# Selecting attention: output projections spread over later cycles, scores re-timed, and a second count ahead of the marks

**Profile.** The page is one execution under the profiler, slowest core; times in us unless marked ns, Lnnn a source line. Parts: engine busy times, 40 slices in busy tenths (PEclk is TensorE's granted clock), DMA queues, the critical chain, the costliest instruction groups (busy, mean ns, idle before and its releaser), DMA issues. The chain is left out here.

```text
span 3109.9 us, 35952 instructions
## 1 busy us (share of the span) xinstructions
PE 2053.6 (66%) x9194; PEld 1198.8 (39%) x9194; DVE 1776.4 (57%) x6288; ACT 1322.6 (43%) x3567; POOL 1103.2 (35%) x1198
## 2 busy tenths in 40 slices
PE   3757742666667776606676566557487988888847
PEld 2536631333323332303333235345354545445335
DVE  4354447888768876767758623444355455554243
ACT  1121127777767875706847421111133333333311
POOL 0002204777647773723746820000133333233100
PEclk9857755555665556555565578668677878778768
DMA  2021121111111111101110200000222212121011
GB/s 73 0 95 56 62 59 32 33 33 41 38 47 33 37 36 52 32 0 33 40 44 18 71 21 4 14 8 34 71 70 63 69 57 72 47 70 59 12 21 54
DMA packets 106095, 132.98 MB, mean 43 GB/s; under 512 B 45480, under 2 KB 45608, under 8 KB 104976
## 3 DMA queue, kind: packets, MB, share of 16 engines
q1 hardware_dynamic: 105872, 130.61, 14.3%
HBM read 90.28 MB, written 40.24 MB: 42 GB/s over the span
## 5 line engine op out<-in xcount | busy, mean ns | idle before, releaser
L1955 ACT ACTIVATE at0l_sgn<-at0l_rest,at0l_state 128x256 bf16<-128x256 f32 (+2 forms) x648 | 390.3, 607 | 64.4 <-DVE at0l_state L2110 45.5
L1867 PE MATMUL at0l_turned<-at0l_q_stack,at0l_k_stack 50*128 50x512 f32 (+3 forms) x512 | 282.8, 552 | 178.7 <-DVEq L2283 108.2
L1219 DVE CUSTOM_DVE_ANT_0 at1l_s<-at1l_s,at1l_causal 128x128 f32<-128x128 f32 (+3 forms) x512 | 241.1, 516 | 164.0 <-PE at1l_s L981 158.8
L1955 ACT ACTIVATE at0l_sgn<-x,at0l_state 128x256 bf16<-128x256 f32 (+2 forms) x504 | 303.2, 606 | 37.1 <-DVE at0l_state L2110 28.2
L2018 POOL TENSOR_TENSOR at0l_below<-at0l_rest,at0l_above 128x256 f32<-128x256 f32 (+2 forms) x216 | 195.2, 912 | 311.3 <-DVE at0l_above L2142 311.0
L1848 PE MATMUL at0l_s<-at0l_k_new,at0l_q_new 48*128 48x128 f32 (+3 forms) x512 | 202.4, 586 | 148.8 <-DVE at0l_top L2065 132.0
L1113 ACT ACTIVATE at1l_prob<-at1l_turned 128x512 f32<-128x512 f32 (+1 forms) x384 | 180.9, 523 | 261.8 <-PE at1l_turned L995 259.8
L1969 ACT ACTIVATE at0l_prob<-at0l_turned 128x512 f32<-128x512 f32 (+1 forms) x384 | 183.6, 514 | 246.8 <-PE at0l_turned L1874 243.6
L2030 POOL TENSOR_SCALAR at0l_drop<-at0l_rest,at0l_thr 128x256 bf16<-128x256 f32 (+2 forms) x216 | 263.9, 1238 | 29.7 <-DVE at0l_thr L2169 29.7
L1867 PEld LDWEIGHTS at0l_turned<-at0l_q_stack,at0l_k_stack 50*128 50x128 f32 x512 | 129.3, 252 | 259.5 <-issue 220.6
L2018 POOL TENSOR_TENSOR at0l_below<-x,at0l_above 128x256 f32<-128x256 f32 (+1 forms) x168 | 151.6, 912 | 206.1 <-DVE at0l_above L2142 206.0
(11 more groups left out here) (596 smaller groups left out, 4624.9 us busy)
## 6 DMA issues: line engine op xcount, KB each, us to landing
at1l_qk_far<-at1l_roped SPq DMA_DIRECT2D x32, 512.0 KB, 2.9
at0l_q_new<-at_qk_far SPq DMA_DIRECT2D x192, 64.0 KB, 2.2
at0l_q_stack<-at_qk_far SPq DMA_DIRECT2D x192, 64.0 KB
at1l_q_stack<-at1l_qk_far SPq DMA_DIRECT2D x192, 64.0 KB, 2.2
at1l_k_stack<-at1l_qk_far SPq DMA_DIRECT2D x192, 64.0 KB, 2.2
at_qk_far<-at0p_roped SPq DMA_DIRECT2D x20, 512.0 KB, 2.8
at0l_k_new<-at_qk_far SPq DMA_DIRECT2D x192, 32.0 KB, 1.8
at0l_k_stack<-at_qk_far SPq DMA_DIRECT2D x192, 32.0 KB
```

Source lines behind the costliest of these rows:

```text
L1219: dve.tensor_tensor_reduce(s[k % 3][:, 0:w], s[k % 3][:, 0:w], causal[:, S - w:S], 1.0, 3 * NEG, ALU.add, ALU.max, top[:, p // 2 % 2, j, q ...
L1867: pe.matmul(bank[:, at:at + (TB - key) * P], k_st[row:row + ROWS, u % 2, key * P:(key + 1) * P], q_st[row:row + ROWS, 2 * (u % 2) + pair % ...
L1955: act.activation(sgn[:, n % 3, 0:w], kept_scores(g, h, t), ACT.Sign, scale=-1.0, bias=state[g % 2][:, MID, col:col + 1], accum_out=signs[: ...
```

**Old kernel.**

| | before |
|---|---|
| time, median of 3 (lowest to highest) | 3113.23 us (3111.66 to 3118.39) |
| the profiled execution: time, span | 3111.62 us, 3109.9 us |
| granted TensorE clock, mean | 0.683 |
| PE busy | 2053.6 us (66%) |
| VectorE (DVE) busy | 1776.4 us (57%) |
| ScalarE (ACT) busy | 1322.6 us (43%) |
| GpSimd (POOL) busy | 1103.2 us (35%) |

**Reference program.**

```python
qr, kr = apply_rope(q, cos, sin), apply_rope(k, cos, sin)      # k, v repeated 4 times
draft = einsum('bhqd,bhkd->bhqk', qr, kr) + causal
_, draft_indices = top_k(draft, 128)
mask = full(neg); mask[draft_indices] = 0                      # and causal
attn = softmax(einsum('bhqd,bhkd->bhqk', qr, kr) / sqrt(16) + mask)
out = einsum('bhqk,bhkd->bhqd', attn, v).reshape(B, Sq, D)
return out @ Wo.T
```

**Modification.** The steps of a batch's end are placed by `batch_done`. For the first three batches the heads are transposed and copied 8 ticks apart, and the projections, additions and writes follow 54 ticks apart, over some three cycles; the last batch keeps 5 ticks. `oT` has four places instead of two. Scores begin at tick -25 instead of -27, row maxima at -22 instead of -26, both every 2.1 ticks instead of 2.25, and the steps behind them move by some ticks. In the second count the wait for GpSimd's marks stands behind the counting instead of ahead of it, and three tiles share the drains that each tile had. The reload of x comes 80 ticks later.

```diff
+SPREAD = 54
-BEGIN, END = -27, CYCLE * (GROUPS - 1) + 224
+BEGIN, END = -27, CYCLE * (GROUPS - 1) + 240
+def batch_done(now, begin, apart, last_apart, count):
+    return [TB * b + n for b in range(B) for n in range(count)
+            if CYCLE * (4 * b + 3) + begin + n * (apart if b < B - 1 else last_apart) == now]
...
-        oT = st.sb("oT", [P, 2, KT, P])
+        oT = st.sb("oT", [P, TB, KT, P])
...
# SyncE
-                for g, _ in due(now, -3):
+                for g, _ in due(now, 1):
                     write_rows(2 * g)
-                for g, _ in due(now, 23):
+                for g, _ in due(now, 24):
                     write_rows(2 * g + 1)
-                for g, i in due(now, 120, 1, B - 1):
+                for g, i in due(now, 200, 1, B - 1):
                     if g == GROUPS - 2:
...
-                for g, n in due(now, 208, 5, TB):
-                    if g % 4 == 3 and g < GROUPS - 1:
-                        write_new(TB * (g // 4) + n)
-                    if g % 4 == 3 and n < 2:
-                        load_old(TB * (g // 4) + n + 2)
+                for n in batch_done(now, 216, SPREAD, 5, TB):
+                    if n < NT - TB:
+                        write_new(n)
+                    if n % TB < 2:
+                        load_old(n + 2)
...
# TensorE
-                for g, n in due(now, 198, 5, TB):
-                    if g % 4 == 3:
-                        turn_heads(TB * (g // 4) + n)
-                for g, n in due(now, 203, 5, TB):
-                    if g % 4 == 3:
-                        project_out(TB * (g // 4) + n)
+                for n in batch_done(now, 198, 8, 5, TB):
+                    turn_heads(n)
+                for n in batch_done(now, 206, SPREAD, 5, TB):
+                    project_out(n)
...
-                for g, tile in due(now, -27, 2.25, 4 * TB):
+                for g, tile in due(now, -25, 2.1, 4 * TB):
                     scores(g, tile)
-                for g, n in due(now, -7, 26, 2):
+                for g, n in due(now, -3, 23, 2):
                     turn_tops(2 * g + n)
...
# ScalarE
-                if n >= 2:
-                    act.wait_ge(wo_ready, n - 1)
-                copy(oT[:, n % 2, :, :], wide[:, :].rearrange("p (k c) -> p k c", k=KT))
+                if n >= TB:
+                    act.wait_ge(wo_ready, n - TB + 1)
+                copy(oT[:, n % TB, :, :], wide[:, :].rearrange("p (k c) -> p k c", k=KT))
...
-                for g, n in due(now, -4, 26, 2):
+                for g, n in due(now, 0, 23, 2):
                     move_tops(2 * g + n)
-                for g, n in due(now, 200, 5, TB):
-                    if g % 4 == 3:
-                        move_heads(TB * (g // 4) + n)
+                for n in batch_done(now, 200, 8, 5, TB):
+                    move_heads(n)
...
# VectorE, count_again and close_group
-                for tile in range(TILES):
-                    h, t = tile_of(tile)
-                    col, w = column(h, t), (t + 1) * P
-                    dve.tensor_scalar(above[:, 0, 0:w], kept_scores(g, h, t), state[g % 2][:, MID, col:col + 1], 0.0,
-                                      ALU.is_ge, ALU.add, accum_out=kept[:, col:col + 1])
+                for first in range(0, TILES, 3):
+                    three = [(n, *tile_of(first + n)) for n in range(3)]
+                    for n, h, t in three:
+                        dve.tensor_scalar(above[:, n, 0:(t + 1) * P], kept_scores(g, h, t),
+                                          state[g % 2][:, MID, column(h, t):column(h, t) + 1], 0.0,
+                                          ALU.is_ge, ALU.add, accum_out=kept[:, column(h, t):column(h, t) + 1])
                     dve.drain()
-                    dve.tensor_tensor(below[:, 0, 0:w], kept_scores(g, h, t), above[:, 0, 0:w], ALU.subtract)
+                    for n, h, t in three:
+                        dve.tensor_tensor(below[:, n, 0:(t + 1) * P], kept_scores(g, h, t), above[:, n, 0:(t + 1) * P],
+                                          ALU.subtract)
                     dve.drain()
-                    dve.max(next8[:, col, :], below[:, 0, 0:w])
+                    for n, h, t in three:
+                        dve.max(next8[:, column(h, t), :], below[:, n, 0:(t + 1) * P])
                     dve.drain()
+                dve.wait_ge(marked, TILES * (g + 1))
                 for n in range(11):
                     settle(g, n)
...
                 with dve.If(still_open):
-                    dve.wait_ge(marked, TILES * (g + 1))
                     count_again(g)
...
# VectorE, the loop
-                for g, tile in due(now, -26, 2.25, 4 * TB):
+                for g, tile in due(now, -22, 2.1, 4 * TB):
                     row_max(g, tile)
-                for g, _ in due(now, -9):
+                for g, _ in due(now, -5):
                     split_tops(2 * g)
-                for g, _ in due(now, 9):
+                for g, _ in due(now, 11):
                     split_tops(2 * g + 1)
...
-                for g, n in due(now, 206, 5, TB):
-                    if g % 4 == 3:
-                        add_out(TB * (g // 4) + n)
+                for n in batch_done(now, 211, SPREAD, 5, TB):
+                    add_out(n)
```

More of the change, by code:

```diff
@@ L1819, in _ @@
                         load_x(i)
-                for g, n in due(now, 196, 1, 2):
-                    if g % 4 == 3:
-                        load_old(TB * (g // 4) + n)
-                for g, n in due(now, 208, 5, TB):
-                    if g % 4 == 3 and g < GROUPS - 1:
-                        write_new(TB * (g // 4) + n)
-                    if g % 4 == 3 and n < 2:
-                        load_old(TB * (g // 4) + n + 2)
+                for n in batch_done(now, 196, 1, 1, 2):
+                    load_old(n)
+                for n in batch_done(now, 216, SPREAD, 5, TB):
[3 more added lines that the diff above has]
+                        load_old(n + 2)
             sp.wait_ge(x_loaded, 16 * (B - 1))
@@ L1914, in project_out @@
                 for k in range(KT):
-                    last = pe.matmul(wide[:, :], oT[:, n % 2, k, :], wo[:, k, :], start=k == 0, stop=k == KT - 1)
+                    last = pe.matmul(wide[:, :], oT[:, n % TB, k, :], wo[:, k, :], start=k == 0, stop=k == KT - 1)
                 last.then_inc(wo_ready, 1)
```

**Estimate beforehand.** The prediction took VectorE with its waits to set the pace of the selecting attention's cycles. Its terms, 45 + 25 + 31 = 101 us less, gave 3012 us, range 2955 to 3065, with chance 0.95 for faster.

**Outcome.** Run time went down by 2.7%.

The changed kernel took 3031.49 us (median, 3028.55 to 3036.85) against 3114.45 us for the kernel before: a ratio of 0.9733, 95% interval 0.9719 to 0.9747, 83 us faster. Its profiled execution has a span of 3028.1 us against 3109.9 us.

What follows compares the result with a forecast made beforehand.

Steps and rivals of the forecast that it cites:

- The second count: Second count on VectorE: counting beside GpSimd's marks hides 27 us, drains for three tiles give about 4 more: 31 us.
- The re-timed scores: VectorE's row maxima: later ticks remove most first-tile waits for scores, 3 us from each of 15 cycles: 45 us.
- The spread batch end: Three cycles that end a batch: spreading their projections gets back 25 of 60 us; projections still hold up PE.

**Why the prediction was right in its time and wrong in one of its reasons.**

The prediction was 3012 us, 101 us less, from three terms; the measured time is 3031 us, 83 us less.

**Main cause.** A cycle here is the time from one group's last settling step to the next group's. The fifteen cycles lost 80.0 us, in two places. The second count on VectorE no longer waits 26.95 us for GpSimd's marks and is shorter itself: the cycle that holds it went from 161.2 to 131.0 us. And the four projections of a batch no longer stand together in one cycle ahead of scores on TensorE: the three cycles that end a batch went from 97.7, 100.3 and 100.9 us to 82.9, 81.2 and 82.3 us, 52.5 us in all. The re-timed scores and row maxima keep the cycles that now hold the other projections from giving most of that back: with the projections spread and nothing else changed, the cycles outside these two places grew by some 31 us, and with all parts by some 3 us. The two cycles behind the first batch took 72.8 and 72.4 us before, 78.3 and 80.4 us with the spread alone, and 73.1 and 75.3 us with all parts; changing the second count alone left them at 72.7 us.

**The second count: right.** Forecast were 27 us for the wait and 4 us for fewer drains, 31 us in all. The count put ahead of the marks, with its fewer drains and nothing else, took 34.1 us from its cycle, and 30.2 us with the rest of the change. The 4 us came from no row, and the drains were worth more: the count took 40.5 us instead of 48.25 us with 48 drains fewer, though it now runs beside GpSimd's marks.

**The spread batch end: right in kind, too large in size.** Forecast was that 25 of 60 us come back, since the projections stay and still hold up TensorE. They do, but both numbers were off. The 60 us came from a stretch of 93 us; the cycles that end a batch took 97.7 to 100.9 us, 25 to 29 us above a plain one, so some 82 us stood there. With the spread alone these cycles lost 52.8 us, some 37 us were given back in the others, and 15.7 us were left; that kernel was about 19 us faster (ratio 0.9938, 0.9913 to 0.9962, some 12 to 27 us). Nor did each projection get a cycle of its own: of the three moved out of the first batch's end, two run in the next cycle, from 905.98 and 960.00 us, and one in the cycle behind it.

**The re-timed scores: right in size by luck, wrong in place.** The step that failed is that VectorE with its waits sets the pace of a plain cycle, so that removing its first-tile waits takes 3 us from each of 15 cycles. The waits did shrink, from 15.7 to 9.1 us in three plain cycles for the first tiles and from 37.2 to 17.5 us at all row maxima, 6.6 us a cycle, but the plain cycle fell only from about 72.4 to 71.1 us. The reason is where in the cycle those waits lie: nearly all beside GpSimd's 24 marks, which run 29.3 us without a pause. GpSimd's row of the kernel before says so, next to one of VectorE in the same cycle:

```profile
750.35 29.29 POOL L2030 TENSOR_SCALAR at0l_drop<-at0l_rest,at0l_thr 128x256 bf16<-128x256 f32 x24 [3.73 <-DVE at0l_thr L2169]
```

```profile
756.63 0.30 DVE L2065 CUSTOM_DVE_ANT_0 at0l_s<-at0l_s,at0l_causal 128x128 f32<-128x128 f32 x1 [3.92 <-PE at0l_s L1848]
```

The wait of 3.92 us ends at 756.6 us, and the marks end at 779.6 us. In the first four plain cycles only the last of a cycle's waits for scores reaches past the marks, by 0.5 to 1.8 us. In one of them the marks end at 634.53 us and the wait 1.5 us later, and GpSimd waits for the count behind it:

```profile
605.23 29.30 POOL L2030 TENSOR_SCALAR at0l_drop<-at0l_rest,at0l_thr 128x256 bf16<-128x256 f32 x24 [3.73 <-DVE at0l_thr L2169]
...
637.96 0.91 POOL L2018 TENSOR_TENSOR at0l_below<-x,at0l_above 128x384 f32<-128x384 f32 x1 [2.16 <-DVE at0l_above L2142]
```

```profile
636.03 0.69 DVE L2065 CUSTOM_DVE_ANT_0 at0l_rest<-at0l_s,at0l_causal 128x512 f32<-128x512 f32 x1 [2.01 <-PE at0l_s L1848]
```

These 1.5 us are about what the plain cycle lost. The changed kernel's cycle is a chain: marks 29.3 us, GpSimd's subtractions at the pace of VectorE's last counts 38.1 us, settling 3.7 us, 71.1 us together. Taking more of the wait away by moving the turned scores, and what follows them, three ticks later left the plain cycle at 70.8 us and made VectorE wait 5.18 us for GpSimd instead. Eight more copies a cycle on ScalarE (4.1 us) left it at 71.1 us; eight more additions on VectorE (5.7 us) made it 73.6 to 74.0 us, half of what they cost: four of them, 2.19 us, lie beside the marks, which hardly change, and four, 3.60 us, beside the subtractions and the settling, which grow by 2.7 us.

The re-timed scores alone still made the kernel about 42 us faster (ratio 0.9866, 0.9841 to 0.9891), because 26.3 us of it came from the cycles that end a batch, whose waits for scores do reach GpSimd. That the sum of this and of 1.3 us from plain cycles came near the 45 us forecast is luck.

In the fifteen cycles the three parts, each alone, took 39.9, 15.7 and 29.8 us, against 45, 25 and 31 us forecast: 85.4 instead of 101 us. All together took 80.0 us. So 9.3 us of the 21 us too many are the spread's, 5.1 us the re-timing's and 1.2 us the count's, and 5.4 us went where the parts meet. At the batch ends the re-timing's 26.3 us and the spread's 52.8 us don't add up, as all parts together took 52.5 us there. What the re-timing then adds is that the projections cost less where they went.

What holds the batch ends at 81 to 83 us is in part the place of the turned scores in TensorE's order: moving them and what follows them three ticks later took these cycles to 76.4 to 76.8 us and the kernel to 3010.45 us. What the rest is was not tried.

**What to carry to other kernels.**

In a loop of groups where engines hand work round, an idle engine's wait is worth its time only if it ends last in that part of the cycle: look for an engine that runs without a pause beside it before adding the wait to a sum. The length of the cycle is found by following one engine's stage from one group to the next and adding what each part is paced by. Two parts that shorten the same cycle need not add up, and work moved out of a crowded cycle has to be counted again where it lands.

**What the runs showed of the hardware.**

In these traces VectorE and GpSimd slow each other where both read SBUF, the on-chip working memory. In the kernel before, where GpSimd was idle beside the second count, the subtractions of VectorE took 424 to 693 ns; in the changed kernel, beside GpSimd's marks, they took up to 1096 ns, and GpSimd's 19 marks took 24.30 us instead of 22.88 us, its last one 2.12 us instead of 1.55 us:

```profile
1273.48 24.30 POOL L2034 TENSOR_SCALAR at0l_drop<-x,at0l_thr 128x256 bf16<-128x256 f32 x19 [4.34 <-DVE at0l_thr L2173]
...
1303.14 2.12 POOL L2034 TENSOR_SCALAR at0l_drop<-at0l_rest,at0l_thr 128x512 bf16<-128x512 f32 x1
```

Eight additions of 384 columns a cycle, put on VectorE, took 550 ns in the median, 718 in the mean and 1265 at most. In one cycle, from 756.92 us, the four beside GpSimd's marks took 0.54 to 0.55 us, and two beside its subtractions, which read two operands each, took 1.25 and 1.26 us. The Trainium skill, "SBUF — State Buffer", section "SBUF: two separate sides", says that the pair of ports that VectorE and GpSimd share is "an exclusive lock, not a bandwidth split", taken by a VectorE operation with two SBUF inputs against a GpSimd operation that reads SBUF. The trace agrees in that single instructions of both engines grow, up to 1096 ns and 2.12 us, while others stay as they were. It was worth little here: the marks of that group took 31.8 us instead of 29.3 us.

Not expected was the price of drains: 48 fewer in the second count went with 7.7 us less, 0.16 us for each, and with 8.7 us less (39.5 us) where the second count alone was changed. The order of the instructions changed with them, three tiles at a time, so what each was worth is not shown.
